# One common order of 720 key steps for four attentions, with the dense work placed between them

**Profile.** How to read it: one execution, slowest core, us unless ns; L and a number is a source line. 1 busy time by engine, 2 the same in 40 slices (tenths; PEclk the granted TensorE clock), 3 DMA queues, 4 the chain that set the end, 5 groups by cost and what they waited for, 6 DMA issues and landing times. The chain is left out here.

```text
span 2903.9 us, 36478 instructions
## 1 busy us (share of the span) xinstructions
PE 2671.4 (92%) x13756; PEld 963.8 (33%) x13756; DVE 2084.0 (72%) x3901; ACT 1624.4 (56%) x1812; POOL 288.5 (10%) x240
## 2 busy tenths in 40 slices
PE   6699899799999699898999998899999889999989
PEld 3322222222223323232233265322222432222256
DVE  5688788688883588687888421788887678888531
ACT  2066566576666147575676722166777427676621
POOL 3200000000002300000000110300000310000110
PEclk9599999899999789999999999799999979999999
DMA  6700400400000720303000100622422242423100
GB/s 201 110 5 5 50 7 7 50 5 9 7 7 17 134 41 9 45 9 46 8 8 9 40 2 1 134 31 35 57 39 30 75 64 38 53 41 50 44 9 22
DMA packets 91679, 112.74 MB, mean 39 GB/s; under 512 B 29168, under 2 KB 62448, under 8 KB 91376
## 3 DMA queue, kind: packets, MB, share of 16 engines
q1 hardware_dynamic: 90272, 108.84, 21.4%
q10 hardware_dynamic: 1232, 1.57, 0.2%
HBM read 73.57 MB, written 27.10 MB: 35 GB/s over the span
## 5 line engine op out<-in xcount | busy, mean ns | idle before, releaser
L988 DVE TENSOR_REDUCE mxa<-ps 128x1 f32<-128x512 f32 (+1 forms) x2880 | 1782.7, 677 | 295.2 <-PE ps L685 291.4
L926 ACT ACTIVATE Ea<-ps 128x1024 f32<-128x1024 f32 (+1 forms) x1440 | 1398.5, 1021 | 668.6 <-PE ps L846 667.2
L685 PE MATMUL ps<-Ka,Qa 96*128 96x512 bf16 (+1 forms) x3072 | 1034.4, 385 | 146.3 <-DVE mxa L988 78.5
L846 PE MATMUL ps<-Qa,Ka 99*128 99x512 bf16 (+1 forms) x2880 | 865.3, 383 | 5.6 <-DMA Qa<-mrowa 3.6
L859 PE MATMUL ps<-Ea,Va 128*32 128x512 f32 (+1 forms) x5760 | 770.1, 607 | 2.2 <-ACT Ea L926 2.2
L685 PEld LDWEIGHTS ps<-Ka,Qa 96*128 96x128 bf16 x3072 | 242.6, 99 | 950.2 <-DVE mxa L988 679.7
L846 PEld LDWEIGHTS ps<-Qa,Ka 99*128 99x128 bf16 (+1 forms) x2880 | 271.7, 99 | 397.8 <-ACT Ea L926 106.7
L724 POOL TENSOR_TENSOR hT<-hT,inverse 64x512 f32<-64x512 f32 x64 | 81.3, 1270 | 1916.1 <-DMA inverse<-inversesa 1808.7
L859 PEld LDWEIGHTS ps<-Ea,Va 128*32 128x32 f32 (+1 forms) x5760 | 113.5, 108 | 294.8 <-issue 272.1
L934 ACT ACTIVATE mrowa<-ps 12x512 bf16<-12x512 f32 x64 | 37.6, 587 | 146.4 <-PE ps L829 139.1
L414 PE MATMUL ps<-hT,wf1d 128*128 128x512 f32 x256 | 114.9, 605 | 4.9 <-ACT hidd L469 4.6
(11 more groups left out here) (73 smaller groups left out, 1005.5 us busy)
## 6 DMA issues: line engine op xcount, KB each, us to landing
q_partsa<-partsd SPq DMA_DIRECT2D x32, 384.0 KB, 2.7
Qa<-q_partsa SPq DMA_DIRECT2D x48, 256.0 KB, 14.1
Qa<-q_partsa SPq DMA_DIRECT2D x96, 128.0 KB, 6.1
Ka<-k_partsa SPq DMA_DIRECT2D x96, 128.0 KB, 6.7
k_partsa<-partsd SPq DMA_DIRECT2D x30, 384.0 KB, 2.7
hT<-O SPq DMA_DIRECT2D x128, 64.0 KB
inverse<-inversesa SPq DMA_DIRECT2D x64, 128.0 KB
Ka<-k_partsa SPq DMA_DIRECT2D x24, 256.0 KB, 17.3
```

Source lines behind the costliest of these rows:

```text
L685: last = eng.matmul(ps[:, bank(place(v, k)), i * a.KBW[kb]:(i + 1) * a.KBW[kb]], Q[0:KQ, ds(j % 2, 1), h, ds(b * BLK + qt * P, P)].rearran ...
L846: last = eng.matmul(ps[0:a.KW[s], h, :], K[0:KQ + KM, ds(j % 2, 1), h, s * P:s * P + a.KW[s]].rearrange("p a t -> p (a t)"), Q[0:KQ + KM, ...
L926: eng.activation(E[0:a.KW[s], ebuf(s), 2 * p:2 * p + 2, :], ps[0:a.KW[s], 2 * p:2 * p + 2, :], ACT.Exp, scale=SCALE).then_inc(s_ex, 1)
L988: eng.tensor_reduce(to, of, AX.X, ALU.max).then_inc(s_max, 1)
```

**Starting point.**

| | before |
|---|---|
| median of 3 runs | 2905.61 us (2904.94 to 2906.69) |
| time of the profiled execution | 2905.67 us |
| span in its profile | 2903.9 us |
| mean granted TensorE clock | 0.948 |
| TensorE (PE) busy | 2671.4 us, 92% |
| VectorE (DVE) busy | 2084.0 us, 72% |
| ScalarE (ACT) busy | 1624.4 us, 56% |
| GpSimd (POOL) busy | 288.5 us, 10% |
| moved by DMA | 112.74 MB |

**Task.**

```python
# layer 0
x = x + _attend(q, k, v) @ out_proj_w.T + out_proj_b      # q, k, v from _layernorm(x); 2048 keys
x = x + _attend(q, k, v) @ co_w.T + co_b                  # q from _layernorm(x), k, v from the context; 1601 keys
x = x + gelu(_layernorm(x) @ ff1_w.T + ff1_b) @ ff2_w.T + ff2_b
# layer 1, x0 and x1 are the halves; sh_*, sc_*, g_* are made from silu(c) @ ada_w + ada_b
x0 = x0 + g_msa * _mha(_mod(_ln(x0), sh_msa, sc_msa), attn_qkv_w, ...)      # the same for x1; 1024 keys each
ox = _attend(qx, ky, vy) @ crs_proj_w + crs_proj_b
oy = _attend(qy, kx, vx) @ crs_proj_w + crs_proj_b                          # 1024 keys each
x = x + concatenate(g_mca * ox, g_mca * oy)
x = x + g_mlp * (gelu(_mod(_ln(x), sh_mlp, sc_mlp) @ mlp_fc1_w + mlp_fc1_b) @ mlp_fc2_w + mlp_fc2_b)
# each _attend
w = softmax(einsum('bhqd,bhkd->bhqk', q, k) / 4); out = einsum('bhqk,bhkd->bhqd', w, v)
```

**Modification.** The stages are gone. A program at build time makes one list of pieces, and every engine walks through this list and does its share of each piece. Its backbone are the 720 key steps of 64 units; a unit is still 512 queries and four heads, but all four groups of heads of one query block come before the next block. The output product, norm, transposes, MLP and next projections of a finished block are placed between the steps of the blocks after it. Searches for a unit are spread, by columns of TensorE's work, over the steps that begin four before the previous unit. Keys stand in eight slots of 512 keys that are loaded again for every unit, queries in three slots, and the exponentials in three. Score banks 0 to 3 go in two pairs to scores, flips, transposes, projections and the MLP's first products; banks 5 to 7 to searches and the other products. The norms' last steps and the splitting of the maxima move from VectorE to GpSimd, the norm's root from ScalarE to GpSimd, and one more part of the split projections from VectorE to ScalarE. Values stay where the value product leaves them, with a column of ones beside each head; they aren't copied for each unit. Below is the core of the diff.

```diff
+MC = 5
+
+NKEYS = (S, SC, S, S)
+N_QUARTERS = 8
+N_QUERIES = 3
+N_EXP = 3
+N_PARTS = 3
+AHEAD = 4
...
+COLUMNS = {"S": 1024, "F": 512, "TR": 2048, "QK": 4096, "V": 4096, "OP": 4096, "FC1": 4096, "FC2": 8192, "FLIP": 512,
+           "MV": 512, "MG": 4096}
+
+
+def columns(piece):
+    return 2300 * len(piece[2]) if piece[0] == "W" else COLUMNS.get(piece[0], 0)
...
+def batch(u, s):
+
+    if s == 0:
+        if u.n == 0:
+            return None
+        w = UNITS[u.n - 1]
+        return w.n, (w.KT - 1,)
+    return u.n, (s - 1,)
+
...
+def beside():
+
+    at = []
+
+    def put(t, *piece):
+        at.append((t, piece))
...
+    def attended(t, st, a, b):
+        put(t + 1, "PRE", st, b)
+        put(t + 6, "OP", st, b, 0)
+        put(t + 7, "OP", st, b, 1)
+        put(t + 7, "LN", st, b)
+        put(t + 10, "TR", st, b)
+        return t + 11
+
+    def mlp(t, st, b):
+        put(t, "PRE2", st, b)
+        for hf in range(2):
+            for i in range(2):
+                for part in range(2):
+                    put(t + i, "FC1", st, b, hf, i, part)
+            t += 3
+            for i in range(2):
+                put(t + 2 * i, "FC2", st, b, hf, i)
...
+    ready = {}
+
+    for b in range(NBLK):
+        ready[0, "k", b] = -1
+    ready[0, "q", 0] = -1
+    t = 1
+    for b in range(1, NBLK):
+        project(t, 0, "q", b)
+        t += 3
+    put(t, "LOAD", "wq2")
...
+
+    for u in UNITS:
+        e = base(u.n + 1)
+        put(e, "OUT", u.n)
+        put(e + 2, "INVERT", u.n)
+        put(e + 3, "BOUNCE", u.n)
+        put(e + 4, "SPREAD", u.n)
+        if u.g % 2:
+            put(e + 5, "DIVIDE", u.n)
+        if u.n >= 1:
+            put(u.base - AHEAD - 0.1, "MAX", u.n)
+            put(u.base - AHEAD + 1.4, "FLIP", u.n)
+            put(u.base - AHEAD + 2, "LAY", u.n)
+        if u.n >= N_QUERIES:
+            t = max(base(u.n - N_QUERIES + 1) + 1, ready[u.a, "q", u.b] + 0.5)
+            put(t, "LOADQ", u.n)
+            assert t + 2 <= base(u.n - 1) - AHEAD, (u.n, t, base(u.n - 1) - AHEAD)
+        for kb in range(u.NKB):
+            q = QUARTER[u.n, kb]
+            if q >= N_QUARTERS:
+                v, before = QUARTERS[q - N_QUARTERS]
+                t = max(base(v) + min(4 * before + 4, UNITS[v].KT), ready[u.a, "k", u.k0 // BLK + kb] + 0.5)
+                put(t, "LOADK", u.n, kb)
+                first = u.base - UNITS[u.n - 1].KT - AHEAD + UNITS[u.n - 1].KT * kb * BLK * TB * HG // (u.NA * BLK)
+                assert t + 1 <= first, (u.n, kb, t, first)
+    return at
+
...
+def before_the_steps():
+    for b in range(NBLK):
+        yield "LN", 0, b
+        yield "TR", 0, b
+        if b >= 1:
+            for c in range(KC):
+                yield "QK", 0, "k", b - 1, c
+            yield "SPLIT", 0, "k", b - 1
+            yield "STORE", 0, "k", b - 1
+    for which, b in (("k", NBLK - 1), ("q", 0)):
+        for c in range(KC):
+            yield "QK", 0, which, b, c
+        yield "SPLIT", 0, which, b
+        yield "STORE", 0, which, b
+    yield "CONST",
+    for v in range(2):
+        yield "LOADQ", v
+        for kb in range(UNITS[v].NKB):
+            yield "LOADK", v, kb
+    yield "LOADQ", 2
+    yield "LOAD", "others"
+    for i in range(S // P // 2):
+        yield "V", 0, i
+    for k in range(UNITS[0].NA):
+        yield "F", 0, k
+        if k == 20:
+            yield "MV",
+        if k in (28, 36, 44):
+            yield "MG", (k - 28) // 8
+    yield "MAX", 0
+    yield "FLIP", 0
+    yield "LAY", 0
+
...
+def order():
+
+    plan = list(before_the_steps())
+    rest = sorted(beside(), key=lambda x: x[0])
+    steps = []
+    for u in UNITS:
+        for s in range(u.KT):
+            gs = u.base + s
+            now = [("S", u.n, s, 0)]
+            if batch(u, s):
+                now.append(("W",) + batch(u, s))
+            while rest and rest[0][0] < gs + 0.5:
+                now.append(rest.pop(0)[1])
+            now.append(("S", u.n, s, 1))
+            while rest and rest[0][0] < gs + 1:
+                now.append(rest.pop(0)[1])
+            steps.append(now)
+    for v in range(1, NU):
+        lo, hi = max(base(v - 1) - AHEAD, 0), base(v) - AHEAD
+        inside = [(gs, i) for gs in range(lo, hi) for i in range(len(steps[gs]))
+                  if columns(steps[gs][i])]
+        total = sum(columns(steps[gs][i]) for gs, i in inside)
+        done, k, NA = 0, 0, UNITS[v].NA
+        follow = {}
+        for gs, i in inside:
+            done += columns(steps[gs][i])
+            n = min(NA, NA * done // total)
+            follow[gs, i] = range(k, n)
+            k = n
+        for gs in range(lo, hi):
+            now = []
+            for i, piece in enumerate(steps[gs]):
+                now.append(piece)
+                now += [("F", v, j) for j in follow.get((gs, i), ())]
+            steps[gs] = now
+    for now in steps:
+        plan += now
+    w = UNITS[-1]
+    plan.append(("W", w.n, (w.KT - 1,)))
+    plan += [piece for _, piece in rest]
...
+        K = sb("K", [P, N_QUARTERS, HG, BLK], BF16)
+        Q = sb("Q", [P, N_QUERIES, HG, BLK], BF16)
+        E = sb("E", [P, N_EXP, HG, BLK])
...
+        def _(eng):
+            def take_score_banks(n):
+                if n >= 2:
+                    eng.wait_ge(s_sfree, n - 1)
+
+            def take_search_bank(n):
+                if n >= 3:
+                    eng.wait_ge(s_rfree, n - 2)
+
...
+                elif kind == "F":
+                    _, v, k = piece
+                    u, n = UNITS[v], r_no[piece]
+                    kb, hd, tiles = u.finds[k]
+                    if k == 0:
+                        eng.wait_ge(s_q[v % N_QUERIES], LOADED * (v // N_QUERIES + 1))
+                    qn = QUARTER[v, kb]
+                    if k == 0 or u.finds[k - 1][0] != kb:
+                        eng.wait_ge(s_k[qn % N_QUARTERS], LOADED * (qn // N_QUARTERS + 1))
+                    take_search_bank(n)
+                    for i, qt in enumerate(tiles):
+                        last = eng.matmul(ps[:, rbank(n), i * u.KBW[kb]:(i + 1) * u.KBW[kb]],
+                                          Q[0:KQ, v % N_QUERIES, hd, qt * P:(qt + 1) * P],
+                                          K[0:KQ, qn % N_QUARTERS, hd, 0:u.KBW[kb]], start=True, stop=True)
+                    last.then_inc(s_rfull, 1)
+                elif kind == "W":
+                    _, v, batch_ = piece
+                    u = UNITS[v]
...
+                elif kind == "FLIP":
+                    n, v = s_no[piece], piece[1]
+                    eng.wait_ge(s_m, MC * (v + 1))
+                    take_score_banks(n)
+                    for t in range(TB):
+                        last = eng.matmul(ps[:, sbank(n), t * P:(t + 1) * P], mp[:, t, :], identb[:, :], start=True, stop=True)
+                    last.then_inc(s_sfull, 1)
...
+                    eng.wait_ge(s_sfree, s_no["FLIP", v] + 1)
+                    eng.dma_start(Q[KQ:KQ + KM, v % N_QUERIES, :, :], mrow[0:KM * HG, :])\
+                        .then_inc(s_laid, 16)
+                elif kind == "OUT":
+                    v = piece[1]
+                    eng.wait_ge(s_pv, base(v + 1))
+                    if v >= 1:
+                        eng.wait_ge(s_pack, PACK * v)
+                    eng.activation(O[:, :], ps[:, 4, :], ACT.Copy).then_inc(s_acc, 1)
...
+        def _(eng):
+            eng.memset(ps[:, 4, :], 0.0).then_inc(s_clear, 1)
+            eng.wait_ge(s_ld["cols"], 16)
+            eng.wait_ge(s_ld["rows"], 16)
+            for piece in plan:
+                kind = piece[0]
+                if kind == "F":
+                    _, v, k = piece
+                    u, n = UNITS[v], r_no[piece]
+                    kb, hd, tiles = u.finds[k]
+                    eng.wait_ge(s_rfull, n + 1)
+                    if len(tiles) > 1:
...
+                elif kind == "MAX":
+                    v = piece[1]
+                    u = UNITS[v]
+                    eng.wait_ge(s_rfree, r_no["F", v, u.NA - 1] + 1)
+                    if v >= 1:
+                        eng.wait_ge(s_m, MC * v)
+                    eng.tensor_reduce(nm[:, :], mx[:, v % 2, :, 0:u.NKB], AX.X, ALU.max, negate=True).then_inc(s_nm, 1)
+                elif kind == "INVERT":
+                    eng.wait_ge(s_pack, PACK * (piece[1] + 1))
+                    eng.reciprocal(sums[:, :], sums[:, :]).then_inc(s_inv, 1)
+                elif kind == "LN":
...
+                elif kind == "MAX":
+                    v = piece[1]
+                    for n in range(MC):
+                        if n == 0:
+                            eng.wait_ge(s_nm, v + 1)
+                            if v >= 1:
+                                eng.wait_ge(s_sfull, s_no["FLIP", v - 1] + 1)
+                        else:
+                            eng.wait_ge(s_m, MC * v + n)
+                        m = n // 2
```

(218 more changed lines are left out.)

1321 lines of the change are left out of this document (516 added, 805 removed).

**Effect.** The edit cost 12.0% of the run time.

The changed kernel took 3251.99 us (median of 4 runs, 3250.17 to 3252.65) against 2905.28 us for the kernel before (median of 4 runs): 1.1196 times as long, interval 1.1177 to 1.1216. It is 12% slower; 2690 us was forecast.

A forecast was written before the change was run, and what follows sets the result against it. TensorE was taken to set the pace: 2545 us of work no order removes (key steps 2045, dense about 500), plus head 70, tail 30 and new waits 45, gave 2690 us, range 2595 to 2795.

The forecast's parts named there:

- the change keeps this work, so the 720 steps cost 720 x 2.84 us: Key steps: scores, searches and weighing on TensorE stay at 2.84 us per step, 2045 us in all.
- The dense products: MLPs, projections, values, output products, transposes and flips on TensorE: 512 us, about 500 at the full clock.
- The stops at stage changes and for key loads: Some 360 of 2904 us are idle time and slow clock around stage changes and loads; nearly all goes.
- The tail: End of the last block: about 30 us beyond its products, instead of the 104 us MLP stretch.
- the forecast gain of 215 us: Whole kernel: forecast at 2690 us, against 2905.28 us measured for the kernel before.
- The head: Inputs, first norms, keys stored and loaded, 64 searches before any score: about 70 us beyond its products.
- The clock: TensorE's granted clock of 0.50 (1.2 GHz) around key loads: this slow time nearly all goes with streamed keys and dense pieces.
- The stated rival: Late reciprocals and flips stop TensorE 4.5 us in each of 64 units: 288 us, about 2930 us; slower had chance 0.04.
- The 4% chance given to slower: Whole kernel: chance 0.04 for slower, against 0.95 for faster by over 0.2% and 0.01 for within 0.2%.
- the prediction's sum had 25: The 64 flips, within the dense work on TensorE: about 25 us.

**Why the prediction was wrong.**

**The main cause.** The kernel became 347 us slower because each weighing product was moved from behind the second pair of a step's score products to between the two pairs. There it comes before the exp of the previous step has ended, and TensorE waits in nearly every step, 257.3 us in 619 waits where the kernel before has 2.2 us; the plain key step grew from 2.84 to 3.13 us. With the weighing alone put back, the changed kernel took 2915.8 us instead of 3252.0; with the weighing alone moved forward, the kernel before took 3227.7 us instead of 2905.2. Each is shown by a run, in both directions. That the second difference, 322 us, is also near the whole loss is in part chance: 203 us of it are longer plain steps, and most of the rest are waits for two copies by ScalarE, of a flip's rows and of a finished accumulator, that the changed kernel hardly has. In the changed kernel the plain steps, 516 without other work, fell from a median of 3.14 to 2.82 us with the weighing late and gave back about 210 of the 336 us; the rest came back in the steps with dense work and flips. Of the 336 us 245 are idle time of TensorE and 90 busy time, part of which is the clock, granted at 0.957 before that edit and 0.972 after it.

**The step that failed: "the change keeps this work, so the 720 steps cost 720 x 2.84 us".** The work was kept, but 2.84 us was a property of the order within a step, not of the work. It was read from a timeline in which TensorE hardly paused, and the four score products, four searches and the weighing were taken as a sum. The prediction didn't follow the path from a pair of scores through ScalarE to its weighing and back to the next pair. From rows of the kernel before it could have been worked out: from the start of a pair to its exp 0.63 us, exp 1.02 us, weighing about 1.0 us, two searches 0.43 us: 3.08 us once these stand in a ring, and 3.13 measured. The ring needs no busy engine: after the change ScalarE was 52% busy and TensorE 84%. What the runs showed in place of 720 x 2.84 us is a step of 3.13 us with the weighing early, and 2.82 us with it late.

**What was left out: function tables.** The dense products were costed in TensorE's time alone. Before, exps and gelus stood in different stages, and ScalarE loaded a table 17 times in all; spread between key steps, nearly each group of four gelus costs two table loads of 1.28 us on ScalarE, 57 loads in all. Replacing the gelus by a function that needs no load took 98 us off the changed kernel, and 54 us off it once the weighing stood late.

**What held.** The stops at stage changes and for key loads did go: TensorE's 58.0 us of waits for keys became none in its list of waits, and from the last weighing to the last product it takes 65 us, where it took 153; 32 of the 65 are products at the full clock. The tail was taken at 30 us beyond its products and has 34. The place of dense work between steps, streaming keys with 42% more bytes moved, and reading all engines' work from one list aren't the main cause: with the weighing late the kernel that has all of them takes 0.4% more than the kernel before, and with no table loads 1.5% less. But they didn't bring the forecast gain of 215 us either.

**The head was mis-sized.** 70 us were allowed beyond its products; the first weighing started at 184.6 us, of which about 61 us are products (an estimate: their number times the distance of their starts at the full clock, 0.43 us for 512 fp32 columns, and half the 0.21 us seen at 1.2 GHz for the 48 products with two columns), so about 124 us are not. One reason is in the rows of the scaling by the norm, the same operation on VectorE before and on GpSimd after: 484 and 477 ns, and 1222 ns. Up to the first weighing the transposes waited 22.1 us for it before and 59.2 us after. Another is the common order: VectorE took up the statistics of the third block's norm only at 47.00 us, behind the splitting of the first projections, for which it had stood idle for 21.85 us. That these lengthened the head is read from the traces and wasn't run by itself.

**The clock.** The prediction expected the time at 1.2 GHz to go with the stage changes. The long stretches of it did go (the longest was 61 us before and 24 us after), but the mean granted clock was 0.948 before and 0.957 after. In the changed kernel about a third of the loss lies in the head, where TensorE waits for norms and loads; the rest is mostly in short stretches at 1.2 GHz near the MLP's first products. One starts at 1334.8 us, when TensorE had just stood idle for 2.13 us and stood idle again for 1.50 us behind the two table loads, and the eight products of the weighing then took 1.91 us instead of 1.05. The clock rose when either cause was taken away: 0.954 to 0.957 in the four runs of the changed kernel, 0.971 to 0.973 in the five with the weighing late, 0.972 to 0.975 in the four with no table loads and the weighing still early, and 0.974 to 0.976 in the four with both. So the short wait in each plain step didn't lower it by itself; moved forward in the kernel before, the weighing left it at 0.945 and 0.951 in two runs. Windows of the changed kernel, then of the one with the weighing late (PE, PEld, DVE, ACT, POOL busy, clock, DMA share, GB/s):

```profile
40.00:60.00 20.00, 7.03 (x17) 3.56 (x16) 3.56 (x12) 3.87 (x6) 8.45 (x8) 0.70 0.12 39
...
400.00:600.00 200.00, 179.29 (x967) 53.17 (x963) 149.34 (x251) 118.24 (x128) 16.94 (x26) 0.99 0.18 46
...
2000.00:2200.00 200.00, 166.59 (x808) 67.99 (x809) 107.53 (x191) 101.55 (x120) 29.69 (x43) 0.94 0.21 57
```

```profile
400.00:600.00 200.00, 194.62 (x1088) 59.05 (x1087) 168.83 (x283) 134.07 (x144) 18.95 (x32) 1.00 0.19 52
```

**The stated rival was the wrong one.** It was said that the time would end on the slower side (2930 us) if late reciprocals and flips stopped TensorE in each unit. It did end slower, but not by this: flips waited for their maxima 3.1 us in total, and VectorE for the packing transfers 28.3 us in two places. The 4% chance given to slower rested on these alone.

**What stays open.** Without the weighing's wait and without table loads the kernel is still 172 us above the forecast. By the trace some 53 us of it are in the head, where the first weighing starts at 189.9 us and about 67 us are products (an estimate as above). A step with a flip, which takes a pair of score banks, lasts 3.95 us in the middle and one without it 2.82 us, so 64 flips cost about 72 us where the prediction's sum had 25. The rest, some 70 us, wasn't separated.

**What to carry to other kernels.**

Before a step's time is carried over to a new order of the same work, follow each result that goes to another engine and comes back, and count what the first engine has to do in between: here 0.87 us of products against 1.28 us from the end of the pair's own turn until the exp is done. A bounded wait in every step doesn't stand out in the busy shares, but it stands first in the list of waits by the number of times. And where work of stages is mixed, look for what an engine must switch, such as ScalarE's function tables, and price the switches on the path of what follows them.

The Trainium skill, "PSUM — Partial Sum Buffer", section "Engine vs sequencer instructions", says that matmuls start and complete in program order and that ScalarE's queue is a strict FIFO; the traces agree: the searches behind the weighing started only after it, though the first had a free bank by then, as the reductions show (2.48 us for four from 505.70 on, so that the second ended near 506.94), and the exps of the pair at 1330.55 us started only at 1334.53, behind four gelus and a table load.

**What the runs showed of the hardware.**

A matmul's row ends later than the next can start (512 bf16 columns, starts 0.22 us apart, rows 0.38 us long), and the time until the consumer starts belongs to the ring: 0.63 us from the start of a pair of scores to its exp. The shown idle time ahead of the weighing is therefore smaller than what it costs: 0.24 us are shown in a step in which the next product could have started 0.41 us earlier (507.02 by the distance of the starts, 507.43 in fact), and which lasts 0.29 us longer than in the kernel before.

GpSimd needed 1222 ns for a subtraction and multiplication of 128x256 fp32 for which VectorE needed 484 ns.

The gain by one cause depended on the other: taking away the table loads gave 98 us with an early weighing and 54 us with a late one. With both causes in place the mean granted clock was 0.957, with either or both gone 0.972 to 0.974.
